# Edge words packed as bytes by 32-bit shift-and-or, transposed by DMA; the norm maximum by matmul

### What is the reference?

```python
# N = 4096 nodes, 256 features, x (4096, 256) f32, adj (4096, 4096) int32 of 0 and 1 (about 0.2% ones)
Wh = x @ W.T
norms = norm(Wh, axis=1)
sim = Wh @ Wh.T / (norms * norms.T + 1e-8)
mask = (adj > 0) | eye(N)
x = layernorm(x + softmax(where(mask, sim, -inf), axis=1) @ Wh)

m = (adj > 0).astype(float32)
agg = m @ x / maximum(m.sum(1), 1)
both = concatenate([x @ W_self + b_self, agg @ W_nb + b_nb])
out = layernorm(x + relu(both @ W_comb + b_comb))
```

### What does the change do?

Edges are now kept as one byte each, and a whole row of 4096 of them is folded once by three 32-bit shift-and-or operations (four bytes in an element) and one multiply-add into 16-bit words of 16 blocks. The words of each row go to their transposed place by a transposing DMA of SyncE's queue; TensorE's transposes, their wait ahead of the similarities, and both conversions out of PSUM are gone. The bit is taken by a shift to the left or to the right. Adjacency quarters follow another plan: one each unit, and up to six more over the whole attention, in place of the table PACKED. The projection is kept in X's tile, and x is read into it a second time once all values are split, in the second and third iteration of the first row tile. The maximum of the norms over partitions is found by a matmul of ones with a diagonal and a reduction along the row, in place of GpSimd's partition_all_reduce; the other such reduction stays. Some loops are unrolled.

```diff
-PACKED = ((1, 2, 2, 2), (1, 1, 1, 2), (1, 1, 1, 1), (1, 1, 1, 1), (0, 1, 1, 1), (0, 1, 1, 1), (0, 1, 1, 0), (0, 0, 0, 0))
+
+
+AHEAD = 6
+PROLOGUE = 4 * SUB
+
+
+def quarters_until(n):
+
+    return min(PROLOGUE + n + min(AHEAD, AHEAD * n // UPS), 4 * NT)
...
-        words = sb("words", [P, NS, NC, SW], u16)
+        words = sb("words", [P, NS, NC // 2, SW], u16)
         mask = sb("mask", [P, BITS, SW], u16)
         adj_in = sb("adj_in", [P, 2, QUARTER], i32)
-        signs = sb("signs", [P, 2, QUARTER], bf16)
-        weighed = sb("weighed", [P, 2, SW], bf16)
+        edges = sb("edges", [P, 2, N], u8)
+        row_words = sb("row_words", [P, 2, NC // 2 * P], u16)
...
-        Wh = words[:, :, :, :].rearrange("p s c w -> p (s c w)").bitcast(f32).rearrange(
-            "p (t d) -> p t d", d=D)
+        Wh = X
...
+        def quarters_packed(s, c, k):
+
+            n = unit_at(s, c, k)
+            return [(q // 4, q % 4) for q in range(quarters_until(n), quarters_until(n + 1))]
+
+        def tiles_finished(s, c, k):
+
+            return [tile for tile, r in quarters_packed(s, c, k) if r == 3]
...
+            def move_words(tile):
+
+                sp.wait_ge(packed, tile + 1)
+                sp.dma_start_transpose(words[:, tile // SUB, :, tile % SUB * P:(tile % SUB + 1) * P],
+                                       row_words[:, tile % 2, :]).then_inc(words_in[tile % 2], 16)
...
-                if s == 0:
-
-                    some = NT // NC
-                    sp.dma_start(X[:, ds(c * some, some), :], xv[:, ds(c * some, some), :]).then_inc(x_in, 16)
+            def load_x(part):
+
+                some = NT // NC
+                if part == 0:
+                    sp.wait_ge(vl_done, NS)
+                sp.dma_start(X[:, part * some:(part + 1) * some, :],
+                             xv[:, part * some:(part + 1) * some, :]).then_inc(x_in, 16)
+
+            def traffic(s, c):
+                end = c == NC - 1
                 for k in range(UNITS):
-                    for tile, q in quarters_packed(s, c, c0, k):
-                        if not (isinstance(tile, int) and tile == NT - 1 and q >= 2):
+                    if s == 0 and c in (1, 2) and k % 2:
+                        load_x(2 * (c - 1) + k // 2)
...
+                    for tile in tiles_finished(s, c, k):
+                        move_words(tile)
...
-            pool.wait_ge(max_done, 1)
-            nc.gpsimd.partition_all_reduce(big[:, 1:2], big[:, 0:1], P, bass.bass_isa.ReduceOp.max).then_inc(all_max, 1)
...
+            pe.wait_ge(max_laid, 1)
+            pe.wait_ge(wh_copied, NS)
+            nc.tensor.matmul(ps[:, 5, 0:P], ones32[:], diag_max[:], start=True, stop=True).then_inc(max_spread, 1)
...
-            def transpose_words(s):
-
-                pe.wait_ge(packed, SUB * (s + 1))
-                since(pe, lows, computed_until(s, 0, 1))
-                since(pe, words_rest, s)
-                for t in range(SUB):
-                    for c in range(NC):
-                        last = nc.tensor.transpose(word_ps[:, c * SW + t * P:c * SW + (t + 1) * P],
-                                                   row_words[:, SUB * (s % 2) + t, c * P:(c + 1) * P], identb[:])
-                last.then_inc(words_t, 1)
...
-                similarities(s, 0, 0)
-                attend_behind(s, 0, 0)
-                if s == 0:
-
-                    pe.wait_ge(fused_copied, 2)
-                if not early:
-                    transpose_words(s)
-                    attend_behind(s, 0, 1)
-                if computed(s, 1):
-                    pe.wait_ge(words_first, s + 1)
-                    pe.wait_ge(words_rest, s + 1)
-                similarities(s, 0, 1)
-                if early:
-                    attend_behind(s, 0, 1)
-                for q in range(2, UNITS):
-                    similarities(s, 0, q)
-                    attend_behind(s, 0, q)
-                for c in range(1, NC):
+                for c in range(NC):
                     for q in range(UNITS):
+                        if s == 0 and c == 0 and q == 1:
+
+                            pe.wait_ge(fused_copied, 2)
...
-                since(act, summed, 3 * tile + (-1, 0, 1, 1)[r])
-                nc.scalar.activation(signs[:, r % 2, :], adj_in[:, r % 2, :], ACT.Sign, bias=minus_half[:, 0:1],
-                                     accum_out=degree[:, ds(tile, 1), r:r + 1].rearrange("p o h -> p (o h)")
-                                     ).then_inc(signed, 1)
+                if r == 0:
+                    since(act, packed, tile - 1)
+                nc.scalar.activation(edges[:, tile % 2, r * QUARTER:(r + 1) * QUARTER], adj_in[:, r % 2, :], ACT.Sign,
+                                     bias=minus_half[:, 0:1], accum_out=degree[:, tile, r:r + 1]).then_inc(signed, 1)
...
-                        act.wait_ge(words_t, s + 1)
-
-                        act.wait_ge(vl_done, NS if s else 1)
-                        nc.scalar.activation(words[:, s, 0, :], word_ps[:, 0:SW], ACT.Copy, bias=WORD_BIAS,
-                                             scale=0.5).then_inc(words_first, 1)
...
-            def add_quarter(tile, r):
-
-                if r == 0:
-                    return
-                dve.wait_ge(signed, quarter(tile, r))
-                nc.vector.tensor_scalar(signs[:, r % 2, :], signs[:, r % 2, :], float(4 ** r), None,
-                                        ALU.mult).then_inc(scaled, 1)
-                dve.wait_ge(scaled, 4 * tile + r)
-
-                since(dve, summed, 3 * tile + r - 1)
-                if r == 1:
-                    since(dve, packed, tile)
-                all_sums = weighed[:, :, :].rearrange("p h w -> p (h w)")
-                nc.vector.tensor_tensor(out=all_sums, in0=signs[:, 0, :] if r == 1 else all_sums,
-                                        in1=signs[:, r % 2, :], op=ALU.add).then_inc(summed, 1)
-
-            def finish_row(tile, slot):
-
-                dve.wait_ge(summed, 3 * tile + 3)
-                nc.vector.tensor_scalar(weighed[:, 1, :], weighed[:, 1, :], 2.0, None, ALU.mult).then_inc(scaled, 1)
-                dve.wait_ge(scaled, 4 * tile + 4)
-                nc.vector.tensor_tensor(out=row_words[:, ds(slot, 1), :].rearrange("p o w -> p (o w)"),
-                                        in0=weighed[:, 0, :], in1=weighed[:, 1, :], op=ALU.add).then_inc(packed, 1)
-
-            def quarter_words(tile, r):
-                add_quarter(tile, r)
-                if r == 3:
-                    finish_row(tile, tile)
+            def pack_row(tile):
+
+                lanes = edges[:, tile % 2, :].bitcast(mybir.dt.uint32).rearrange("p (r e w) -> p r e w", e=2, w=P)
+                pairs = lanes[:, :, 0, :].rearrange("p (a e) w -> p a e w", e=2)
+                dve.wait_ge(signed, 4 * tile + 4)
+                nc.vector.scalar_tensor_tensor(lanes[:, :, 0, :], lanes[:, :, 1, :], 1, lanes[:, :, 0, :],
+                                               ALU.logical_shift_left, ALU.bitwise_or).then_inc(folded, 1)
+                dve.wait_ge(folded, 3 * tile + 1)
+                nc.vector.scalar_tensor_tensor(pairs[:, :, 0, :], pairs[:, :, 1, :], 2, pairs[:, :, 0, :],
+                                               ALU.logical_shift_left, ALU.bitwise_or).then_inc(folded, 1)
+                dve.wait_ge(folded, 3 * tile + 2)
+                nc.vector.scalar_tensor_tensor(pairs[:, 0, 0, :], pairs[:, 1, 0, :], 4, pairs[:, 0, 0, :],
+                                               ALU.logical_shift_left, ALU.bitwise_or).then_inc(folded, 1)
+                dve.wait_ge(folded, 3 * tile + 3)
+
+                if tile >= 2:
+                    dve.wait_ge(words_in[tile % 2], 16 * (tile // 2))
+                half = NC // 2 * P
+                nc.vector.scalar_tensor_tensor(row_words[:, tile % 2, :], edges[:, tile % 2, half:2 * half],
+                                               float(2 ** BITS), edges[:, tile % 2, 0:half],
+                                               ALU.mult, ALU.add).then_inc(packed, 1)
+
+            def bit_of(dst, w, c, b):
+
+                n = BITS * (c // 2) + b
+                return nc.vector.tensor_scalar(
+                    dst, w, abs(14 - n), 0x4000,
+                    ALU.logical_shift_left if n <= 14 else ALU.logical_shift_right, ALU.bitwise_and)
...
+            nc.vector.tensor_scalar(diag_max[:], ident32[:], big[:, 0:1], None, ALU.mult).then_inc(max_laid, 1)
             split_units(NS - 1)
-            quarter_words(SUB - 1, 3)
+            dve.wait_ge(max_spread, 1)
+            nc.vector.tensor_reduce(out=big[:, 1:2], in_=ps[:, 5, 0:P], op=ALU.max, axis=AX.X).then_inc(all_max, 1)
+            pack_row(SUB - 1)
...
+                if c == 0 and k == 0:
+                    for odd in range(2):
+                        dve.wait_ge(words_in[odd], 16 * (SUB // 2) * (s + 1))
                 for b in (2 * pair_of(k), 2 * pair_of(k) + 1):
```

(86 more changed lines are left out.)

51 lines of the change are left out of this document (21 added, 30 removed).

### What did one profiled run look like?

The page is one execution under the profiler, slowest core; times in us unless marked ns, Lnnn a source line. Parts: engine busy times, 40 slices in busy tenths (PEclk is TensorE's granted clock), DMA queues, the critical chain, the costliest instruction groups (busy, mean ns, idle before and its releaser), DMA issues.

```text
span 964.2 us, 17022 instructions
## 1 busy us (share of the span) xinstructions
PE 874.7 (91%) x5956; PEld 580.1 (60%) x5956; DVE 689.4 (71%) x1772; ACT 381.6 (40%) x544; POOL 29.3 (3%) x45
## 2 busy tenths in 40 slices
PE   6784897889989999999989989988999999999995
PEld 5662555546656676776767757777455555555553
DVE  3885877688869879978878887877844644454464
ACT  3894866665665565553534524211111011001101
POOL 1110000000000000000000000000000000000000
PEclk9996999999999999999999989999999999999998
DMA  6760788876887978996996989777000000000000
GB/s 219 228 210 20 231 252 264 259 201 171 229 223 200 241 192 211 235 238 131 225 230 151 245 186 219 171 136 126 17 1 22 15 7 22 22 0 22 22 14 29
DMA packets 210573, 140.69 MB, mean 146 GB/s; under 512 B 123088, under 2 KB 194128, under 8 KB 210512
## 3 DMA queue, kind: packets, MB, share of 16 engines
q1 hardware_dynamic: 208448, 138.44, 56.5%
q10 hardware_dynamic: 2064, 1.44, 0.5%
HBM read 76.94 MB, written 33.55 MB: 115 GB/s over the span
## 4 chain that ended last, share of the span: by engine, by line
issue 96%; DVE 2%; POOL 1%; PE 1%; ACT 0%; POOLq 0%; DVEq 0%
DVE values L958 1%; PE ps L508 1%; ACT values L751 0%; DVE exps_split L988 0%; DVE weighed L895 0%; POOL rstd L407 0%; DVE Pl L1012 0%; ACT signs L724 0%; DVE mask L972 0%; DVE signs L887 0%; ACT ps L765 0%; POOLq L405 0%; DVE similar L1057 0%; DVE words L1075 0%; POOL mscale L401 0%
## 5 line engine op out<-in xcount | busy, mean ns | idle before, releaser
L531 PE MATMUL ps<-values,Ph 128*128 128x257 f16 x1024 | 280.9, 274 | 20.0 <-DVE mixed L1029 12.8
L533 PE MATMUL ps<-values,Ph 128*128 128x256 f16 x1024 | 281.6, 275 | 0.0
L535 PE MATMUL ps<-values,Pl 128*128 128x257 f16 x1024 | 279.9, 273 | 0.0
L508 PE MATMUL ps<-similar 128*128 128x512 f16 x864 | 206.5, 389 | 38.8 <-DVE exps_split L988 14.9
L604 PE MATMUL ps<-mask,values 128*128 128x512 f16 x1024 | 224.9, 379 | 0.5 <-DVE mask L1127 0.4
L724 ACT ACTIVATE signs<-adj_in,minus_half 128x1024 bf16<-128x1024 int32 x128 | 147.2, 1151 | 102.2 <-DMA adj_in<-in_adj_dram 70.3
L604 PEld LDWEIGHTS ps<-mask,values 128*128 128x128 f16 (+1 forms) x1024 | 99.6, 98 | 116.8 <-DVE mask L1127 0.9
L508 PEld LDWEIGHTS ps<-similar 128*128 128x128 f16 x864 | 83.9, 99 | 135.4 <-issue 31.9
L765 ACT ACTIVATE ps<-ps,exp_bias 128x1024 f32<-128x1024 f32 (+1 forms) x80 | 79.6, 995 | 129.3 <-PE ps L508 129.3
L531 PEld LDWEIGHTS ps<-values,Ph 128*128 128x128 f16 x1024 | 99.3, 97 | 47.5 <-DVE Pl L1003 9.8
L533 PEld LDWEIGHTS ps<-values,Ph 128*128 128x128 f16 x1024 | 99.7, 97 | 21.4 <-issue 0.3
(11 more groups left out here) (113 smaller groups left out, 685.8 us busy)
## 6 DMA issues: line engine op xcount, KB each, us to landing
adj_in<-in_adj_dram SPq DMA_DIRECT2D x128, 512.0 KB, 4.8
kept_exps<-exps_split SPq DMA_DIRECT2D x112, 256.0 KB, 4.9
X<-in_x_dram SPq DMA_DIRECT2D x4, 1024.0 KB, 7.5
out_dram<-similar SPq DMA_DIRECT2D x8, 512.0 KB, 2.9
row_words<-in_x_dram SPq DMA_DIRECT2D x4, 512.0 KB, 5.8
mirror_in<-in_x_dram SPq DMA_DIRECT2D x4, 512.0 KB, 6.1
mirror_in<-kept_exps SPq DMA_TRANSPOSE x112, 4.5
mixed<-in_L_gnn_W_comb_dram ACTq DMA_DIRECT2D x1, 512.0 KB, 9.9
```

What stands on the lines that cost most here:

```text
L508: last = nc.tensor.matmul(sim_ps[k % 2][:, kk * SW:(kk + 1) * SW], similar[:, hj, d, ds(jb * P, P)], similar[:, hi, d, s * SW:(s + 1) * SW ...
L531: nc.tensor.matmul(out_ps[:, t, 0:D + 1], hi, row[:, 0:D + 1], start=first and kk == 0, stop=False, skip_group_check=True)
L533: nc.tensor.matmul(out_ps[:, t, 0:D], hi, row[:, LOW:LOW + D], start=False, stop=False, skip_group_check=True)
L535: last = nc.tensor.matmul(out_ps[:, t, 0:D + 1], lo, row[:, 0:D + 1], start=False, stop=end and kk == 1, skip_group_check=True)
```

### How fast was the old version?

| | |
|---|---|
| time, median of 3 runs | 967.36 us (964.21 to 968.51) |
| the profiled execution | 966.01 us, span 964.2 us |
| busy: PE, DVE, ACT, POOL | 874.7, 689.4, 381.6, 29.3 us |
| mean granted TensorE clock | 0.979 |
| PE similarities (L508), idle before them | 38.8 us, of it 14.9 after VectorE's low halves (L988), 10.8 after the words (L1075) |
| PE attention (L531), idle before them | 20.0 us, of it 12.8 after the reading of the tile's result (L1029) |
| VectorE waits for mirrored blocks (L1003) | 33.1 us |

### What did the forecast say?

TensorE, busy for 91% of the span, was taken to bound the kernel, so gains count only where it waits or loses work. The sum was 967.4 - 12 - 8 - 9 + 6 = 944 us, range 926 to 962.

### Did it help?

Faster: a run takes 3.0% less time than it did.

The kernel takes 938.2 us (median, 936.49 to 942.61) against 967.93 us before, a ratio of 0.9703 (95% interval 0.9667 to 0.974): 29.7 us less. The span of the profiled execution is 934.7 us, 29.5 less.

What follows compares the result with a forecast made beforehand.

Steps and rivals of the forecast that it cites:

- -12 for the head: Ahead of attention: earlier value scale, unit 1's similarities not waiting for words, and some clock time back save 12 us.
- -8 for the transposes: On TensorE: 16 word transposes of 1.06 us in all, done eight times, go away, saving 8 us.
- -9 for VectorE's relief: TensorE's waits for low halves (14.9 us) and at tile ends (12.8 us) shrink by 9 us as VectorE gets lighter.
- +6 for the DMA: Added transfers and evenly spread adjacency cost 5 us over three tiles, plus 1 us for late words at the second tile.
- a value scale that comes some 10 us earlier: Ahead of attention: the maximum by matmul is out soon after the unit split ends at about 72.5 us.
- similarities that no longer wait for words: Ahead of attention: similarities of unit 1 no longer wait for words at all; counted within the 12 us.
- the clock part of 2 us: Ahead of attention: 24 similarity matmuls take 7.80 us at a low clock; part of about 2 us comes back.
- the 2.0 estimated: Packing on VectorE: four shift or add operations take 2.0 us a row, where a row cost 4.1 us.
- 60 were forecast: VectorE's cheaper row packing gives back 60 us of its time in all, most of it idle time for VectorE.
- 5 us for the DMA over three tiles: Later attention tiles: 32 transposing transfers and five more quarters, about 11 us of transfer with 6 us free, cost 5 us.
- some 17 quarters in the fifth and sixth tiles: The fifth and sixth row tiles load some 17 adjacency quarters of 0.5 MB each instead of 12.
- 1 us for words that arrive late: At the second row tile, words arriving late by the new transfers cost 1 us.

### Why was the prediction right, and where its terms were off?

The forecast was 944 us (926 to 962) by a sum of -12 for the head (the stretch up to the first attention matmul), -8 for the transposes, -9 for VectorE's relief and +6 for the DMA; measured were 938.2 us, from 967.9. The direction and the size hold. The terms hold less well.

**The main cause.** The words no longer pass through TensorE and PSUM. With that path alone put back (16 transposes at the head of each row tile, the conversions by ScalarE and VectorE, and the similarities' waits for them) the kernel took 953.98 us, 16.2 +- 5 us more than the kernel after, out of a gain of 29.7, and more than any other part. The former plan, by which quarters of the adjacency are read, put back cost 8.0 +- 5, the maximum on GpSimd 6.7 +- 5, and VectorE's former load 6.1 +- 5.4. All four together cost 36.0 +- 4.3, which is the whole gain and 6 us that the rest of the change costs. In the profiles, 10.3 us of the gain are TensorE's busy time, and 19.2 its idle time.

**"The word transposes leave TensorE, 8 us": the time was right, the term mis-sized.** The transposes alone, put back with nothing that waits for them, cost 6.4 +- 5 us; with their waits they cost 16.2 +- 5. The waits that hung on them were left out of the sum except at the very first tile. They came at other heads too: before, the similarities of the second, third and sixth tile waited 3.03, 3.44 and 4.37 us, and started each time 0.1 us after VectorE's conversion of the words. At the second tile that conversion came late since VectorE was still packing a quarter of the adjacency that had landed late. The idle time ahead of the similarities had been 38.8 us, of which 21.6 were waits for words (for the first of them, 10.8 us, the late scale was a cause as well), and is 12.2 now. But these 21.6 us are not the price: with the path put back only one later head waited so long (4.5 us), and TensorE's waits for the low halves and at the tile ends were 9.5 us shorter than in the kernel after (25.2 against 34.7), so one wait takes the place of another. How the 9.8 +- 5.3 us beyond the transposes are shared between waits and the rest stays open.

**The head, "12 us": right as a sum, shared out wrongly.** The sum rested on a value scale that comes some 10 us earlier, and on similarities that no longer wait for words. The first attention matmul came 11.2 us earlier (91.91 against 103.08), though it stood up to 3.3 us later in other profiles of kernels with the same way to the maximum. The scale came 13.4 us earlier (71.80 against 85.19 us), but the maximum on GpSimd put back delayed the first attention matmul only to 99.20 us; TensorE has two units of similarities to do without the scale. The Trainium skill, page "GPSIMD Engine Reference", section "4.1 Engine selection", names GpSimd as the engine for a reduction along partitions. For one number per partition this case measures otherwise: with GpSimd the result's first use starts at 83.31 us, 14.4 us after the operation that makes the input starts (68.90), and by the matmul of ones with a diagonal and a VectorE reduction along the row the same stretch is 4.1 us (65.06 to 69.19). Of the clock part of 2 us was expected back, and 0.8 came: the 48 similarity matmuls of the head took 14.25 us, where they had taken 15.01.

**"Of the waits for the low halves and at the tile ends I take 9 us": this step failed as it was put.** Those waits were 14.9 and 12.8 us; they are 10.1 and 24.6, so together 7 us longer. VectorE did become lighter (1.83 us a row, as against the 2.0 estimated, and 71.8 us less in all, where 60 were forecast; 2.1 us for each of 32 rows would have been 67), and a load of 50 us put back on it cost 6.1 +- 5.4 us. The relief is worth about that, two thirds of the term, but it does not show in those two waits. The plan of the adjacency is no full reason: with the former plan put back alone they were 17.6 and 16.2 us, 33.8 together and still longer than before. With the words' path put back alone they were 6.7 and 18.5, 25.2 together. That fits a TensorE that is no longer held up at the heads of the tiles and waits at the next places instead.

**"5 us for the DMA over three tiles": a cost did arise there, and the plan as a whole was misjudged.** The forecast counted some 17 quarters in the fifth and sixth tiles; by the code it is 16, and the six extra ones all fall in the first tile, not over the whole attention. In the sixth tile the share of the DMA engines went from 0.94 to 1.04 (a share of busy records, so it can pass 1) and the tile from 62.5 to 69.5 us (69.2 in a second profile of the same kernel); the fifth and seventh did not become longer. That full DMA engines are the reason is not shown: a quarter took a median of 4.8 us from issue to landing in the fifth tile before and after, and 4.5 and 4.7 in the sixth. What grew is the time that SyncE's queue spent issuing, one transfer after the other: 55.6 us in the 69.5 of the sixth tile, where it had been 43.2 in 62.5. The words' transfers are among it, and a mirrored block took 1.55 us to issue instead of 1.40 (medians). That fits quarters that are asked for late; no run separates the queue from the engines. The way this reaches TensorE is ScalarE's order. From the timeline of the kernel after, at the start of the sixth tile, ScalarE, VectorE and TensorE:

```profile
469.94 1.15 ACT L698 ACTIVATE edges<-adj_in,minus_half 128x1024 uint8<-128x1024 int32 x1 [2.96 <-DMA adj_in<-in_adj_dram]
...
471.08 0.64 ACT L738 ACTIVATE ps<-ps,exp_bias 128x512 f32<-128x512 f32 x1
...
472.37 0.69 DVE L959 TENSOR_TENSOR exps_split<-ps,exps_split 128x512 f16<-128x512 f32 x1 [2.05 <-ACT exps_split L747]
...
474.32 0.68 DVE L857 SCALAR_TENSOR_TENSOR edges<-edges 128x512 uint32<-128x512 uint32 x1
...
476.65 1.66 DVE L1000 SCALAR_TENSOR_TENSOR mixed<-ps,rsum,X 128x256 f32<-128x256 f32 x4
...
477.27 0.37 PE L532 MATMUL ps<-values,Ph 128*128 128x257 f16 x1 [8.08 <-DVE mixed L1000]
```

A quarter lands late, the exponentials stand behind its signs, the low half 2.05 us later behind those, then the packing of a row, and only then is the last tile's result read; TensorE waited 8.08 us. In all, ScalarE's waits for adjacency between 400 and 560 us rose from 25.2 to 76.7 us, and its waits for TensorE's similarities fell from 39.3 to 8.2: before, it stood ready ahead of them, and now it does not. With the former plan the fifth and sixth tiles took 9.5 us less. What the forecast did not see is that the even plan brings more in the first two tiles (9.1 us, by the same run) and in the last two (5.1): put back, the former plan made the kernel 8.0 +- 5 us slower, not faster. Part of that may come from the new transfers of the words, which with the former plan hold SyncE's queue for 67.2 us behind the packing of their rows, against 17.1 with the new one; that was not separated.

Of the transfers that carry the words: the median from issue to landing was 3.0 us for 64 KB, and 4.7 for the mirrored blocks of 256 KB. The Trainium skill, page "DMA: Bandwidth & Descriptors", section "Rules for kernel authors", says that under 64 KB a transfer is mostly overhead. These are just at that size, and a quarter of the bytes took 3.0/4.7 = 64% of the time, which points the same way, though the two transfers also differ in where they read. The forecast charged 1 us for words that arrive late; neither TensorE nor VectorE shows a wait for them.

The sum came within 6 us by luck, since errors offset. Against the parts as the runs price them: the words -16 for -8, the head's maximum -7 for -12 (its wait for the words belongs to the words), VectorE's load -6 for -9, and in place of +6 for plan and transfers -8 for the plan and +6 for all the rest of the change.

### What carries over to other kernels?

A step that goes through TensorE and PSUM can cost more than its matmuls (here 16.2 +- 5 us against 6.4 +- 5) where it needs two other engines to finish it: each of them does it in its own order, behind whatever it waits for, and TensorE then waits for both. Put the one step back with its waits and once without them, and the two prices come apart. When loads are spread evenly, ask at each stage what the issuing queue already has in its list, how full the DMA is, and which engine's list the late load stands in; a ScalarE that must first sign a late block holds up exponentials that were ready. And a wait by name can grow while its cause gets lighter, so the price of an engine's load is better read by putting the load back than by its waits. A part put back into a new kernel is priced beside the new parts, and one of them may make it dearer than it was.

### What did the runs show of the hardware?

- GpSimd's partition_all_reduce of one column is recorded as 0.38 us in the kernel with that maximum put back, but 7.07 us pass after it, and 5.99 ahead of it, as "issue"; the second one in the kernel after has 0.50 us and 6.92 behind it. The record is no price.
- TensorE's clock at the head falls in one execution and not in another, with the same code at that place and the same wait. The 16 matmuls of the fused weights took 3.62 us in the kernel after, and 6.04 in the run with VectorE's load, both behind a wait of about 2.1 us; the granted clock over them was 1.00 and 0.60 (2.4 GHz, and mostly the 1.2 GHz level). That alone moves the head by 2.4 us between executions, and may be one source of the spread in the single differences. All six profiled kernels with the matmul maximum have that wait of 2.1 us, and the 24 matmuls of the fused weights behind it ran from start to start of the first and last in 4.97, 4.97, 6.09, 6.66, 7.22 and 7.39 us; the three with GpSimd's maximum lack it, and there it was 5.02 us each time. The granted clock in the two stretches, in that order (columns as in the stretches above):

```profile
66.00:70.00 4.00, 4.00 (x21) 3.54 (x21) 3.87 (x11) 1.41 (x1) 0.83 (x2) 1.00 0.16 61
```

```profile
68.00:75.00 7.00, 6.80 (x20) 5.69 (x21) 4.76 (x13) 1.83 (x2) 1.90 (x3) 0.60 0.21 73
```

- A transposing transfer costs its queue more than a plain one to issue: the words' 64 KB took 1.24 us of SyncE's queue (median of 32), the plain 512 KB quarters in the fifth and sixth tiles of attention 0.57 and 0.51 (medians).
- A 32-bit shift-and-or of VectorE with 512 elements took 686 ns, with 256 elements 425 and with 128 elements 292: by the two ends 1.03 ns an element and 0.16 us beside. Each element carries four edges.
